# Value copies, one-hot transposes, taken flags and output bias of a top-10 cross-attention layer, done in another place and form

### What is the reference?

```python
score = x @ score_w.T + score_b                 # (2, 512)
idx   = top_k(score, 10)                         # ten tokens of each batch
xs    = x[idx]                                   # (2, 10, 128)
q, k, v = xs @ Wq + bq, ctx @ Wk + bk, ctx @ Wv + bv
o     = softmax(q k^T / sqrt(8)) v               # 16 heads
x     = x.at[idx].set(o @ out_w.T + out_b)       # goes on into layer 1
```

### Which lines change?

Four things are placed or formed otherwise. The copies of the four layers' values out of PSUM go from ScalarE to VectorE, between the rank and the one-hot. The eight transposes of `onehot` stand together ahead of the q projection, in two banks of their own, and VectorE copies them out instead of ScalarE. The broadcast of the taken flags is made from `onehotT` with a float32 matrix of ones (10 x 128) and stands ahead of the score matmuls, and the masking of `xT` follows the queries on VectorE; the bf16 copy of the flags and its matmuls are gone. The output bias is added after the product, both batches in one bank, and one ScalarE copy takes the result.

```diff
--- before.py
+++ after.py
@@ -208,6 +208,7 @@
+        ones_ten = sb("ones_ten", [TOPK, P])
...
-        l0_flags = t_buf[0:B, 0, 0:N]
...
+            pool.memset(ones_ten[:, :], 1.0).then_inc(S("const.base"), 1)
...
@@ -1128,11 +1129,6 @@
             pe.matmul(ps[:, 1, 0:B * M], swap[:, :], kc[:, 2, :], start=True, stop=True).then_inc(S("ctx.swapped"), 1)
 
 
-            pe.wait_ge(S("L0.flags.sb"), 1)
-            pe.wait_ge(S("ctx.v"), 1)
-            for b in range(B):
-                pe.matmul(ps[:, (2, 5)[b], :], ident16[0:B, b:b + 1].broadcast_to([B, P]), l0_flags, start=True, stop=True
-                          ).then_inc(S("L0.taken"), 1)
             pe.wait_ge(S("L0.rank"), 1)
             for t in range(QB):
                 mm = pe.transpose(ps[:, 4, t * B:(t + 1) * B], tokrank[:, t * P:(t + 1) * P], ident[0:2, 0:2])
@@ -1143,18 +1139,20 @@
                     mm = pe.matmul(ps[:, 3, b * TOPK:(b + 1) * TOPK], x[:, b * QB + t, :], onehot[:, b, t, :],
                                    start=(t == 0), stop=(t == QB - 1))
             mm.then_inc(S("L0.picked"), 1)
-
-            def turn_picked(b):
+            for b in range(B):
+                if b == 0:
+                    pe.wait_ge(S("ctx.k"), 4)
+                    pe.wait_ge(S("ctx.v"), 4)
                 for t in range(QB):
-                    mm = pe.transpose(ps[0:TOPK, (6, 0)[b], t * P:(t + 1) * P], onehot[:, b, t, :], ident[:, :])
-                mm.then_inc(S("L0.onehotT.mm"), 1)
-
+                    mm = pe.transpose(ps[0:TOPK, 5 + b, t * P:(t + 1) * P], onehot[:, b, t, :], ident[:, :])
+            mm.then_inc(S("L0.onehotT.mm"), 1)
             pe.wait_ge(S("L0.picked.sb"), 1)
             pe.matmul(ps[:, 4, 64:64 + B * TOPK], wT[:, 0, :], l0_xs[:, :], start=True, stop=True
                       ).then_inc(S("L0.q.mm"), 1)
-            pe.wait_ge(S("ctx.k"), 4)
-            pe.wait_ge(S("ctx.v"), 4)
-            turn_picked(0)
+            pe.wait_ge(S("L0.onehotT"), 1)
+            for b in range(B):
+                pe.matmul(ps[:, 2 * b, :], ones_ten[:, :], onehotT[:, b, :, :].rearrange("r t n -> r (t n)"),
+                          start=True, stop=True).then_inc(S("L0.taken"), 1)
             pe.wait_ge(S("L0.qblk"), 1)
             for b in range(B):
                 for c in range(2):
@@ -1162,7 +1160,6 @@
                                    l0_qblk[:, b, c * 80:(c + 1) * 80], kc[:, 0, b * M:(b + 1) * M],
                                    start=True, stop=True)
             mm.then_inc(S("L0.s"), 1)
-            turn_picked(1)
             pe.wait_ge(S("L0.p"), 1)
             for n in range(4):
                 mm = pe.transpose(ps[0:M, 3, n * 80:(n + 1) * 80], l0_p[:, n, :], ident[0:80, 0:80])
@@ -1172,18 +1169,16 @@
                 mm = pe.matmul(ps[:, 4, b * 160:(b + 1) * 160], vc[:, 0, b, :], l0_pt[:, b * 160:(b + 1) * 160],
                                start=True, stop=True)
             mm.then_inc(S("L0.oT.mm"), 1)
-            for b in range(B):
-                pe.matmul(ps[0:TOPK, 7 - 2 * b, 0:D], ones_row[:, 0:TOPK], row("L0_xattn_out_b"), start=True, stop=False)
             pe.wait_ge(S("L0.oT"), 1)
             for b in range(B):
-                mm = pe.matmul(ps[0:TOPK, 7 - 2 * b, 0:D], l0_ot[:, b, :], wT[:, 3, :], start=False, stop=True)
+                o = ps[0:TOPK, 7, b * D:(b + 1) * D]
+                pe.matmul(o, l0_ot[:, b, :], wT[:, 3, :], start=True, stop=False)
+                mm = pe.matmul(o, ones_row[:, 0:TOPK], row("L0_xattn_out_b"), start=False, stop=True)
             mm.then_inc(S("L0.ao.mm"), 1)
             pe.wait_ge(S("L0.ao"), 1)
             pe.wait_ge(S("ctx.rope"), 1)
             pe.wait_ge(S("L0.kept"), B)
-            pe.wait_ge(S("L0.onehotT"), B)
             for b in range(B):
-                pe.wait_ge(S("L0.ao"), b + 1)
                 pe.matmul(ps[:, b, :], l0_ao[:, b, :], onehotT[:, b, :, :].rearrange("r t n -> r (t n)"),
                           start=True, stop=True).then_inc(S("L0.putT"), 1)
 
@@ -1462,35 +1457,20 @@
             act.wait_ge(S("cols.made"), 1)
             for layer, bias in enumerate((col("L0_xattn_in_proj_b", 1), None, col("L2_xattn_ca_bk"), None)):
                 act.wait_ge(S("ctx.mm"), layer + 1)
-                bank = (5, 6, 7, 0)[layer]
-                src, values = ps[:, bank, 0:B * M], ps[0:M, bank, 160:160 + B * D]
+                src = ps[:, (5, 6, 7, 0)[layer], 0:B * M]
                 if bias is None:
                     copy(kc[:, layer, :], src, "ctx.k")
                 else:
                     act.activation(kc[:, layer, :], src, ACT.Identity, bias=bias).then_inc(S("ctx.k"), 1)
-                if layer == 2:
-                    act.wait_ge(S("L0.flags"), 1)
-                    copy(l0_flags, l0_sc, "L0.flags.sb")
-                    act.wait_ge(S("heads.base"), 3)
-                    copy(vc2[:, :, :, 0:DH], values.rearrange("p (b h d) -> p b h d", b=B, d=DH), "ctx.v")
-                else:
-                    copy(vc[:, layer, :, :].rearrange("p b d -> p (b d)"), values, "ctx.v")
-
-            def picked_out(b):
-                act.wait_ge(S("L0.onehotT.mm"), b + 1)
-                copy(onehotT[:, b, :, :].rearrange("p t n -> p (t n)"), ps[0:TOPK, (6, 0)[b], :], "L0.onehotT")
 
             act.wait_ge(S("L0.picked"), 1)
             copy(l0_xs[:, :], ps[:, 3, 0:B * TOPK], "L0.picked.sb")
-            picked_out(0)
             act.wait_ge(S("L0.sub"), 1)
             act.activation(l0_p, l0_p, ACT.Exp, scale=HEAD_SCALE).then_inc(S("L0.exp"), 1)
-            picked_out(1)
             act.wait_ge(S("L0.t"), 1)
             copy(l0_pt, ps[0:M, 3, 0:B * 160], "L0.pt")
             act.wait_ge(S("L0.ao.mm"), 1)
-            for b in range(B):
-                copy(l0_ao[:, b, :], ps[0:TOPK, 7 - 2 * b, 0:D], "L0.ao")
+            copy(l0_ao[:, :, :].rearrange("p b d -> p (b d)"), ps[0:TOPK, 7, 0:B * D], "L0.ao")
 
             if stop >= 1:
                 project_out(qT, "L1.sa.q.mm", 2, "L1.sa.qk")
@@ -1897,12 +1877,20 @@
 
             then(dve.memset(l0_next[:, TOPK - 8:8], TAKEN))
             then(dve.match_replace(l0_sc, l0_next[:, :], l0_left, TAKEN))
-            dve.tensor_scalar(l0_sc, l0_sc, TAKEN, None, ALU.is_equal).then_inc(S("L0.flags"), 1)
-            dve.wait_ge(S("L0.flags"), 1)
+            then(dve.tensor_scalar(l0_sc, l0_sc, TAKEN, None, ALU.is_equal))
             then(dve.tensor_tensor_scan(l0_left, l0_sc, l0_zero, 0.0, ALU.add, ALU.add))
             dve.tensor_tensor(tokrank, l0_left, l0_sc, ALU.mult).then_inc(S("L0.rank"), 1)
 
 
+            dve.wait_ge(S("heads.base"), 3)
+            for layer in range(4):
+                dve.wait_ge(S("ctx.k"), layer + 1)
+                src = ps[0:M, (5, 6, 7, 0)[layer], 160:160 + B * D]
+                if layer == 2:
+                    dve.tensor_copy(vc2[:, :, :, 0:DH], src.rearrange("p (b h d) -> p b h d", b=B, d=DH)
+                                    ).then_inc(S("ctx.v"), 1)
+                else:
+                    dve.tensor_copy(vc[:, layer, :, :].rearrange("p b d -> p (b d)"), src).then_inc(S("ctx.v"), 1)
             dve.wait_ge(S("L0.rankT"), 1)
             for b in range(B):
                 r = ps[:, 4, 0:QB * B].rearrange("p (t b) -> p t b", b=B)[:, :, b]
@@ -1912,10 +1900,10 @@
             dve.wait_ge(S("L0.onehot"), 1)
             then(dve.tensor_reduce(kept[:, :], onehot[:, :, :, :].rearrange("p b t r -> p (b t) r"), AX, ALU.add))
             then(dve.tensor_scalar(kept[:, :], kept[:, :], -1.0, 1.0, ALU.mult, ALU.add))
+            dve.wait_ge(S("L0.onehotT.mm"), 1)
             for b in range(B):
-                dve.wait_ge(S("L0.taken"), b + 1)
-                dve.scalar_tensor_tensor(half(xT, b), ps[:, (2, 5)[b], :], 0.0, half(xT, b), ALU.is_equal, ALU.mult
-                                         ).then_inc(S("L0.kept"), 1)
+                ins = dve.tensor_copy(onehotT[:, b, :, :].rearrange("p t n -> p (t n)"), ps[0:TOPK, 5 + b, :])
+            ins.then_inc(S("L0.onehotT"), 1)
             dve.wait_ge(S("L0.q.mm"), 1)
             then(dve.tensor_scalar(l0_q[:, :], ps[:, 4, 64:64 + B * TOPK], col("L0_xattn_in_proj_b"), None, ALU.add))
             for b in range(B):
@@ -1925,6 +1913,11 @@
                     head_mask[:, :].unsqueeze(2).broadcast_to([P, H, TOPK]), ALU.mult)
             ins.then_inc(S("L0.qblk"), 1)
 
+
+            for b in range(B):
+                dve.wait_ge(S("L0.taken"), b + 1)
+                dve.scalar_tensor_tensor(half(xT, b), ps[:, 2 * b, :], 0.0, half(xT, b), ALU.is_equal, ALU.mult
+                                         ).then_inc(S("L0.kept"), 1)
 
             dve.wait_ge(S("L0.s"), 1)
             s = ps[0:80, 7, 0:4 * M].rearrange("p (n m) -> p n m", m=M)
```

More of the change, by code:

```diff
@@ L433, in _ @@
                 pool.memset(ranks[:, r:r + 1], float(r + 1)).then_inc(S("const.base"), 1)
-            pool.wait_ge(S("const.base"), 7 + TOPK)
+            pool.wait_ge(S("const.base"), 8 + TOPK)
```

### What does the profiler show before the change?

The page is one execution under the profiler, slowest core; times in us unless marked ns, Lnnn a source line. Parts: engine busy times, 40 slices in busy tenths (PEclk is TensorE's granted clock), DMA queues, the critical chain, the costliest instruction groups (busy, mean ns, idle before and its releaser), DMA issues.

```text
span 543.1 us, 8012 instructions
## 1 busy us (share of the span) xinstructions
PE 398.2 (73%) x2719; PEld 208.0 (38%) x2719; DVE 365.9 (67%) x810; ACT 249.8 (46%) x489; POOL 239.3 (44%) x377
## 2 busy tenths in 40 slices
PE   6979768847888999998988772566665664532697
PEld 3736644624334533434243550222232222221546
DVE  1654655364999711338584469999989898989542
ACT  2213423323100367660626327899977793334341
POOL 4033114355300244441301315999978895435420
PEclk9759855997899999999999995555555556665599
DMA  9400000000000000000000002798877586113301
GB/s 262 152 1 1 4 0 1 1 0 0 1 2 1 1 1 2 1 1 1 0 1 2 1 2 39 135 151 144 154 120 127 106 142 129 27 31 66 72 1 39
DMA packets 88975, 26.09 MB, mean 48 GB/s; under 512 B 81061, under 2 KB 88167, under 8 KB 88935
## 3 DMA queue, kind: packets, MB, share of 16 engines
q1 hardware_dynamic: 88935, 25.58, 24.1%
HBM read 5.61 MB, written 0.52 MB: 11 GB/s over the span
## 4 chain that ended last, share of the span: by engine, by line
PE 38%; DVE 32%; POOL 19%; issue 6%; ACT 2%; DMA 2%; POOLq 0%; DVEq 0%; ACTq 0%
POOL k_stack L565 13%; DVE k_stack L2012 8%; PE ps L826 5%; PE ps L841 4%; POOL stats L556 3%; PE ps L627 3%; PE ps L728 3%; DVE stats L2092 3%; PE ps L738 2%; DVE xh L1577 2%; DVE cr_max L1815 2%; DVE st L1568 2%; DVE cr_sum L1829 2%; PE ps L619 2%; PE ps L904 2%
## 5 line engine op out<-in xcount | busy, mean ns | idle before, releaser
L2092 DVE TENSOR_REDUCE stats<-ps 128x2 f32<-128x1024 f32 x64 | 77.7, 1213 | 2.4 <-PE ps L1255 2.0
L1533 ACT ACTIVATE e_buf<-ps,stats,sders 128x512 f32<-128x512 f32 x88 | 67.6, 773 | 18.4 <-POOL stats L556 18.4
L1275 PE MATMUL ps<-k_stack,q_stack 128*32 128x128 bf16 x512 | 38.2, 305 | 41.6 <-DVE k_stack L2105 41.4
L565 POOL TENSOR_SCALAR k_stack<-e_buf,stats 128x512 int16<-128x512 f32 x88 | 63.0, 728 | 2.1 <-DVE stats L2099 1.5
L1396 ACT ACTIVATE e_buf<-ps 128x1024 f32<-128x1024 f32 (+3 forms) x44 | 28.2, 710 | 58.5 <-PE ps L826 58.5
L1275 PEld LDWEIGHTS ps<-k_stack,q_stack 128*32 128x32 bf16 x512 | 22.1, 128 | 70.9 <-DVE k_stack L2105 68.8
L422 POOL TENSOR_SCALAR_AFFINE_SELECT e_buf<-e_buf 128x256 f32<-128x256 f32 x44 | 17.8, 413 | 67.2 <-ACT e_buf L1396 66.5
L473 POOL TENSOR_SCALAR rstd<-mv 128x4 f32<-128x4 f32 x18 | 4.1, 230 | 97.4 <-DVE mv L1571 94.4
L1255 PE MATMUL ps<-q_stack 32*128 32x512 bf16 x128 | 37.8, 591 | 12.2 <-ACT e_buf L1533 8.7
L2012 DVE TENSOR_REDUCE k_stack<-ps 128x4 f32<-128x1024 f32 (+3 forms) x32 | 45.0, 1481 | 2.5 <-PE ps L785 2.5
L782 PE MATMUL ps<-q_stack,qk 32*128 32x256 f32 (+3 forms) x256 | 27.6, 501 | 10.3 <-DVE k_stack L2012 7.4
(11 more groups left out here) (269 smaller groups left out, 880.8 us busy)
## 6 DMA issues: line engine op xcount, KB each, us to landing
wsq<-in_squares SPq DMA_DIRECT2D x3, 384.0 KB, 5.0
k_stack<-k_stack SPq DMA_TRANSPOSE x64, 3.1
spread<-in_spread SPq DMA_DIRECT2D x1, 896.0 KB, 6.7
x<-in_x SPq DMA_DIRECT2D x1, 512.0 KB, 4.5
l_w<-in_L_xattn_W_ff SPq DMA_DIRECT2D x2, 256.0 KB, 7.1
l_w<-in_L_xattn_fc_w SPq DMA_DIRECT2D x2, 256.0 KB, 7.8
l_w<-in_L_xattn_ff_w SPq DMA_DIRECT2D x1, 512.0 KB, 8.8
out<-x SPq DMA_DIRECT2D x2, 256.0 KB, 2.3
```

The lines of the kernel that those rows point to most:

```text
L565: pool.tensor_scalar(t_rows[n % TURNING][:, j, :], e_ring[n % len(e_ring)][:, j, :], stats[:, 2, c:c + 1], 0.0, ALU.mult, ALU.add).then_in ...
L1275: mm = pe.matmul(ps[BAND * band:BAND * (band + 1), 7, qb * P:(qb + 1) * P], v_band[:, kb, b, V * band + v, :], t_keys[n % len(t_keys)][:, ...
L1533: act.activation(e_ring[n % len(e_ring)][:, j, :], ps[:, 2 * (n % 3) + j, :], ACT.Exp, bias=stats[:, 1, c:c + 1], scale=sders[:, 8:9], acc ...
L2092: dve.tensor_reduce(stats[:, 0, c:c + 2], ps[:, 2 * (n % 3):2 * (n % 3) + 2, :], AX, ALU.max, negate=True).then_inc(S("ints.nm"), 1)
```

### What were the times without the change?

| | |
|---|---|
| median of 3 | 542.15 us (539.71 to 544.86) |
| profiled execution | 544.86 us, span 543.1 us |
| TensorE busy | 398.2 us (73%) |
| VectorE busy | 365.9 us (67%) |
| ScalarE busy | 249.8 us (46%) |
| GpSimd busy | 239.3 us (44%) |

### What was expected?

It took one long dependent chain to bound the kernel, with the first attention layer wholly on it. Moved pieces summed to +7.1 us, less about 1 us for an earlier clock rise: +6, 548.2 us, range 544.3 to 551.5.

### Faster or slower?

The edit cost 1.2% of the run time.

| | before | after |
|---|---|---|
| median of 4 | 541.15 us (539.71 to 544.86) | 548.35 us (547.43 to 549.78) |
| ratio | 1 | 1.0122 (95% interval 1.0092 to 1.0154) |
| profiled execution | 544.86 us, span 543.1 us | 548.17 us, span 546.5 us |
| VectorE busy | 365.9 us | 367.9 us |
| ScalarE busy | 249.8 us | 247.0 us |

What follows compares the result with a forecast made beforehand.

Steps and rivals of the forecast that it cites:

- flags' pair ahead of the scores: First attention layer: new float32 pair, like the 3.75 us put-back matmuls, starts 0.8 us before queries are ready: +2.7 us.
- one-hot transposes ahead of the q projection, their copies ahead of its bias: First attention layer: eight transposes, 2.1 us, hide a 0.25 us wait: +1.8; two VectorE copies, about 0.69 us each: +0.8.
- output bias behind the product, one wide copy: First attention layer: four bias passes, 1.0 us, leave the reduction's shadow: +0.9 us; the single wider ScalarE copy: +0.1.
- value copies on VectorE ahead of the one-hot: Between rank and one-hot: four copies, 1.45 us, about 0.65 hidden behind the rank's transposes: +0.8 us.
- The masking of xT hides: First attention layer: masking of xT runs under the other batch's matmuls and the scores; no time added.
- All of it at the granted clock of 0.50: First attention layer: the +7.1 us assumes TensorE's clock at 0.50, seen from 20 to 43 us before the change.
- The denser work lifts the clock earlier and gives back about 1 us: TensorE, kept busier, gets its clock rise before 43 us, which may return about 1 us: +6 instead of +7.1.
- The strongest way to no slowdown: Clock rises well ahead of put-back and next layer's projections, gaining 3.9 and 1.8 us: 543.5 us; within 1% given 0.39.

### Why the prediction held, and which of its steps missed

The forecast was +6 us, to 548.2 us, made of +7.1 us of work that comes onto the chain (the run of operations in which each waits for the one before) less 1 us by the clock. The cause of the 1.22% (6.6 us) is that four pieces of work came to stand on the serial chain of layer 0, where every small operation waits for the one before. The largest is the broadcast of the taken flags: a pair of float32 matmuls ahead of the scores, 3.78 us, of which 0.7 ran while the queries were made. With this piece alone put back, in its old place and in bf16, the kernel took 1.0064 of the time before instead of 1.0122, and the chain was 3.05 us shorter; with it done twice, 1.0190 (1.0114 to 1.0266), and 3.40 us longer. With flags, transposes and bias all put back it took 1.0006 (0.9965 to 1.0047).

In the stretch from VectorE's first operation on the token scores to the put-back (the matmuls that write the results into `xT`), without the picking matmuls (those that fetch the ten rows of each batch), it takes 25.65 us after and 18.83 before, 6.82 more. By piece:

| piece | forecast | measured |
|---|---|---|
| flags' pair ahead of the scores | +2.7 | +3.05 |
| one-hot transposes ahead of the q projection, their copies ahead of its bias | +1.8 and +0.8 | +2.00 |
| output bias behind the product, one wide copy | +0.9 and +0.1 | +1.17 |
| value copies on VectorE ahead of the one-hot | +0.8 | +0.60 |
| sum | +7.1 | +6.82 |

The flags were put back alone, the transposes on top of them, the bias alone; the value copies are what was left when the other three were back (19.43 against 18.83). A series that puts back one piece after another adds up by construction. What is not given by it is that the bias was worth 1.17 us put back alone and again 1.17 as the last of the three (20.60 to 19.43), so it did not depend on the others.

- *The value copies hide partly behind the rank's transposes, +0.8:* held. The four took 1.40 us and delayed the one-hot by 0.60.
- *The transposes move from gaps into the chain, and VectorE's copies out of PSUM come ahead of the q bias:* held, over by 0.6. The transposes took 1.73 us on the chain, not 2.1. That is not the clock: with the bf16 flags they took the same 1.73 us with the clock at 0.50 from before the picking on. Before, they ran as two groups of four, 1.02 and 1.06 us; all eight in a row were busy for 1.86 us, and the first 0.15 of it ran under the last picking matmul. The copies took 0.64 us each, not 0.69, and with the flags put back the q bias behind them was 0.16 us of the chain instead of 0.25.
- *The flags' pair costs as much as the put-back pair, less 0.8 us under the queries:* held. 3.78 us, against 3.75 for the put-back, with 0.73 hidden. The forecast's +2.7 is less than its own terms give: 3.75 less 0.8 is 2.95, near the measured 3.05, and with it the sum would have been +7.35. In bf16, at the same place, it took 1.03 us, and the chain was 2.76 us shorter. The Trainium skill ("FP8 and Floating Point Precision", TensorE Precision Notes) says that true FP32 takes four passes through the array; the trace agrees, with 3.78 against 1.03. The Trainium skill ("TensorE: Matmul & The Clock Gate", "Wait — 56ns, not 53.3ns?") gives 426.7 ns from start to start for 512 columns at 1.2 GHz; by these two pages of the Trainium skill eight passes make an estimate of 3.41 us, and doubling the pair added 3.41 us (7.19 less 3.78).
- *Four bias passes leave the shadow of the reduction, +0.9, and the wider ScalarE copy costs +0.1:* held, under by 0.17. Products and bias took 2.19 us on the chain instead of 1.04, the copy 0.38 instead of 0.28, and the put-back followed it 0.1 us sooner.
- *The masking of xT hides:* held. The second mask (0.69 us, from 29.98) ran under the scores, and VectorE took the scores' maximum 0.02 us after they ended.
- *All of it at the granted clock of 0.50:* missed. In the profiled execution after, the clock fell at 22.8 us, not at 19.3, and the picking matmuls took 1.99 us instead of 3.60. That gave back 1.6 us that the sum did not have. As far as the profiles show that is luck and not the change: four of the kernels give TensorE the same work up to there, and in their profiles the picking took 1.99 us (the kernel after), 2.08 (bias put back), 3.50 (doubled flags) and 3.59 (bf16 flags).
- *The denser work lifts the clock earlier and gives back about 1 us:* missed. It rose at 50.0 us instead of 43.2, which is 9.2 us behind the start of the put-back instead of 7.8, and layer 1's projections lost another 0.7 us.
- *The strongest way to no slowdown (the clock rises well ahead of the put-back):* did not come; in none of the eight kernels was the clock above 0.50 when the put-back started.

So in the profile +6.8, -1.6 by the late fall, +0.7 by the later rise and +0.25 from the start (x landed 0.4 us later) make +6.15 us at the first values copy of layer 1, 46.62 against 52.77 us. The forecast 548.2 lies by the measured 548.35, and the work was right to 0.3 us, but the clock term came out only by luck: about -1.0 forecast for an earlier rise, -0.9 measured, as the sum of a late fall and a later rise. What stays open is how often each kernel meets the clock dips later on. One, between about 254 and 270 us, costs 4.65 us where it comes. It stood in the profile of the run with flags and transposes put back, which was 2.0 us shorter in layer 0 than the run with the flags alone put back and yet no faster (both 1.0064). It stood as well in the profile with three pieces put back, which came to 1.0006, so why those 2.0 us did not show in the time stays open.

### What carries over to other kernels?

Ask of each moved operation what its engine would otherwise be doing at that point: bias matmuls, transposes and copies that were off the chain in the shadow of another engine's step cost most of their length, here 6.8 us together, once the chain had to pass through them (3.05 of the pair's 3.78 us, 0.60 of the value copies' 1.40). A 0/1 matrix that is only broadcast need not be float32; in bf16 this pair was 2.75 us shorter in the same place, with two more ScalarE copies that stayed off the chain (the gain did not show in the whole time, 1.0107 with an interval of 1.0063 to 1.0150). And to judge a change of half a per cent, compare the stretch that it touches in the traces, since whole times differ by several us between executions of one kernel.

### What was unexpected of the hardware?

The granted clock of TensorE changes at moments that vary between executions and are not simply tied to gaps: before, it fell at 19.3 us, just as TensorE took up work after a gap of 0.45 us; after, at 22.8 us, when TensorE had been busy for 1.8 us without a gap, and having stood idle for 1.1 us at 1.00 ahead of that. It stayed at 0.50 through 9 us of unbroken work (41 to 50 us). The Trainium skill ("TensorE: Matmul & The Clock Gate", "What's actually happening") calls the monitor's window free-running, so that the point of change varies from run to run. The traces agree: in four kernels with the same work up to there the same picking matmuls took 1.99, 2.08, 3.50 and 3.59 us. In four of the eight profiles a spell of 0.50 came between 254 and 278 us, and the part took 31.2 us instead of 26.6.
